# New values in one batch per sequence, V gathers paced by the V projection, and the first output head prepared inside attention

**Profile.** One profiled execution on the slowest core, in us unless ns is written; L12 is line 12 of the kernel. 1 busy time (PEld: TensorE's weight loads), 2 busy tenths in 40 slices (PEclk: granted clock), 3 DMA queues, 4 the chain that ended last, 5 costly groups with the idle time before them and its releaser, 6 DMA issues.

```text
span 1217.6 us, 27691 instructions
## 1 busy us (share of the span) xinstructions
PE 1159.4 (95%) x7946; PEld 1009.8 (83%) x7946; DVE 857.2 (70%) x1865; ACT 818.7 (67%) x1835; POOL 727.7 (60%) x715
## 2 busy tenths in 40 slices
PE   2889999999989999999999999999999799999998
PEld 0466778888868999999999999999999777777775
DVE  5667888888714777787778778777778655654464
ACT  1366778888826888888888888888888622222320
POOL 0257678888850566676676676676677835543311
PEclk9899999999989999999999999999999999999999
DMA  8999846655594899989899989989895777877001
GB/s 335 405 403 355 323 148 197 178 179 169 170 321 106 279 314 326 333 293 329 296 332 295 330 288 322 303 289 326 300 314 184 247 244 249 283 221 219 5 1 69
DMA packets 216289, 312.95 MB, mean 257 GB/s; under 512 B 20420, under 2 KB 176836, under 8 KB 207108
## 3 DMA queue, kind: packets, MB, share of 16 engines
q1 hardware_dynamic: 189090, 224.34, 55.5%
q0 software_dynamic: 26240, 86.79, 21.0%
q10 hardware_dynamic: 866, 0.79, 0.2%
HBM read 265.57 MB, written 46.27 MB: 256 GB/s over the span
## 4 chain that ended last, share of the span: by engine, by line
PE 84%; DVE 4%; issue 4%; DMA 3%; SPq 2%; ACT 2%; POOL 1%; DVEq 0%; ACTq 0%; POOLq 0%
PE o_ps L1097 18%; PE proj_ps L997 18%; PE s_ps L1060 16%; PE acc L1151 12%; PE pt_ps L1075 9%; PE turn_ps L1009 3%; DMA w_sb<-w 2%; PE o_ps L1110 2%; PE l_ps L985 2%; PE acc L1190 2%; DVE wo_lo L1444 2%; SPq L448 1%; PE acc L1181 1%; PE acc L1205 1%; PE o_ps L1083 1%
## 5 line engine op out<-in xcount | busy, mean ns | idle before, releaser
L629 POOL DMA_INDIRECT vt<-vcache,v_now x256 | 293.4, 1146 | 69.4 <-issue 67.5
L1097 PE MATMUL o_ps<-probs_t,vt 128*128 128x128 f32 x2048 | 270.7, 275 | 1.4 <-issue 1.3
L1407 DVE CUSTOM_DVE_ANT_0 probs<-s_ps,mask 128x544 f32<-128x544 f32 x256 | 184.0, 719 | 110.3 <-issue 109.0
L1097 PEld LDWEIGHTS o_ps<-probs_t,vt 128*128 128x128 f32 x2048 | 248.9, 192 | 2.0 <-issue 2.0
L899 ACT ACTIVATE probs_t<-pt_ps 128x512 f32<-128x512 f32 x256 | 152.2, 594 | 72.6 <-PE pt_ps L1075 72.0
L917 ACT ACTIVATE probs<-probs,low 128x544 f32<-128x544 f32 x256 | 190.5, 744 | 0.7 <-DVE low L1407 0.7
L1362 DVE TENSOR_TENSOR k_lo<-kt,k_hi 128x544 fp32r<-128x544 f32 x256 | 188.4, 736 | 1.5 <-ACT k_hi L856 1.5
L639 POOL TENSOR_TENSOR straight<-straight,crossed 128x512 f32<-128x512 f32 x80 | 117.7, 1471 | 97.0 <-DVE sumsq L1328 96.6
L1060 PE MATMUL s_ps<-k_hi,q_hi 128*128 128x288 f32 (+1 forms) x512 | 169.3, 331 | 2.7 <-DVE low L1407 2.5
L856 ACT ACTIVATE k_hi<-kt 128x544 fp32r<-128x544 f32 x256 | 167.4, 655 | 0.0
L997 PE MATMUL proj_ps<-w_hi,x1t_hi 128*128 128x512 f32 x384 | 159.7, 416 | 8.1 <-ACT square L887 5.6
(11 more groups left out here) (130 smaller groups left out, 2308.6 us busy)
## 6 DMA issues: line engine op xcount, KB each, us to landing
kt<-kcache SPq DMA_DIRECT2D x512, 128.0 KB
w_sb<-w SPq DMA_DIRECT2D x33, 1024.0 KB, 11.0
w_raw<-wqkv SPq DMA_DIRECT2D x22, 1024.0 KB, 5.6
qk_scratch<-staged SPq DMA_DIRECT2D x80, 256.0 KB, 2.8
q_raw<-qk_scratch SPq DMA_DIRECT2D x32, 512.0 KB, 4.8
o_scratch<-o_sb POOLq DMA_DIRECT2D x30, 512.0 KB
inv_b<-inv_scratch SPq DMA_DIRECT2D x8, 1920.0 KB, 15.6
o_raw<-o_scratch SPq DMA_DIRECT2D x7, 2048.0 KB, 11.6
```

What stands on the lines that cost most here:

```text
L629: pool.indirect_dma_start(vt[:, k, j], None, vcache.rearrange("r (f n) -> (r f) n", f=HALVES), bass.IndirectOffsetOnAxis(ap=v_now[:, c, f ...
L1097: last = pe.matmul(o_ps[:, h, 0:P], vt[:, f, j, h * D:(h + 1) * D], probs_t[:, n % 2, j * P:(j + 1) * P], start=(j == 0), stop=False)
L1407: dve.tensor_tensor_reduce(probs[:, n % (2 * PER)], scores_ps, mask[:, n // HK % 2], -SCALE, 3e38, ALU.add, ALU.min, low[:, n % 4:n % 4 + 1])\
```

**Timings so far.**

- time, median of three runs: 1216.79 us (1213.91 to 1217.77)
- the profiled execution's own time: 1219.19 us
- its span in the profile: 1217.6 us
- mean granted TensorE clock: 0.989
- PE busy: 1159.4 us, 95% of the span
- DVE, ACT, POOL busy: 857.2, 818.7, 727.7 us
- chain that ended last, share of PE: 84%
- attention's product with cached values, PE L1097: 270.7 us busy, x2048
- one sequence of attention (8 slots) in the steady part: 18.1 us

**Computes.**

```python
B, S, HID = (4, 128, 512)      # here 32 sequences of 32 tokens
D, HQ, HK = (128, 32, 8)
PAGES, PSIZE, NPP = (64, 32, 16)
...
q = _rope(_rmsnorm(q, q_norm_w), pos)
k = _rope(_rmsnorm(k, k_norm_w), pos)
kc = k_cache[block_table].reshape(bsz, L, HK, D)   # L = 512 cached keys
vc = v_cache[block_table].reshape(bsz, L, HK, D)
k_all = jnp.concatenate([kc, k], axis=1)           # and 32 new ones
v_all = jnp.concatenate([vc, v], axis=1)
...
scores = jnp.einsum('bqhd,bkhd->bhqk', q, k_all) * SCALE
scores = jnp.where(valid[:, None, None, :], scores, -1e+30)
probs = jax.nn.softmax(scores, axis=-1)
o = jnp.einsum('bhqk,bkhd->bqhd', probs, v_all)
return jnp.einsum('bse,de->bsd', o.reshape(bsz, seqlen, HQ * D), Wo)
```

**Change tried.** Both halves of a sequence now accumulate side by side in the same PSUM banks (`o_ps[:, h, 0:256]`). The two transposes of `new_p` and the matmuls with the new values are done once per sequence, in its last slots, except in the last sequence, where each half is still done by itself. The transposed `new_p` goes into the buffer of the transposed probabilities instead of a spare part of an output bank. VectorE copies the output in two parts of two banks, one before and one after the score reduction of the same slot. Each of the first 16 gathers of V waits for one more unit of the V projection. The first head's `wo_hi` and `wo_lo` are computed in the last slots of attention, and its `o_hi` ahead of ScalarE's last slot.

```diff
-        new_ps = o_ps[:, PER - 1, P:2 * P]
+        new_ps = pt_ps[0][:, 0:HALVES * P]
...
+        def last_of_all(t, n):
+
+            return isinstance(t, int) and TB * t + n // HK == NB - 1
...
+                        pool.wait_ge(s_square, QK_UNITS + (b * HALVES + f) * NCH + j + 1)
                         gather(b, f, j)
...
-                    pool.wait_ge(s_pvn, k)
+                    pool.wait_ge(s_pvn, TB * t + x // HALVES)
...
-                    if n % PER == 1:
-                        k = TP // PER * t + (n - 2) // PER
-                        act.wait_ge(s_nt, k + 1)
-                        if after_start(k - 1):
-                            act.wait_ge(s_pvn, k - 1)
-                        act.activation(new_t[:, (n - 2) // PER % 2], new_ps, ACT.Copy).then_inc(s_ntc, 1)
+                    b, alone = TB * t + (n - 2) // HK, last_of_all(t, n - 2)
+                    if n % HK == 1 or n % PER == 1 and alone:
+                        f = (n - 2) // PER % HALVES
+                        half = slice(f, f + 1) if alone else slice(0, HALVES)
+                        act.wait_ge(s_nt, TP // PER * t + (n - 2) // PER + 1)
+                        if after_start(b):
+                            act.wait_ge(s_pvn, b)
+                        act.activation(new_t[:, half], new_ps.rearrange("p (f n) -> p f n", f=HALVES)[:, half],
+                                       ACT.Copy).then_inc(s_ntc, 1)
...
+                if n == TP - K_AHEAD:
+                    act.wait_ge(s_qlo, 2 * NB)
+                    act.wait_ge(s_oin[0], 64)
+                    act.activation(wo_hi[:, 0], wo_raw[0][:, 0], ACT.Copy).then_inc(s_wohi, 1)
+                if n == TP:
+                    act.wait_ge(s_o_late, LATE)
+                    act.wait_ge(s_onorm, 2)
+                    act.activation(o_hi[:, 0].rearrange("d (b s) -> d b s", s=SEQ), o_raw[0][:, :, 0:SEQ], ACT.Copy)\
+                       .then_inc(s_ohi, 1)
...
-                if isinstance(h, int) and h == 0:
-                    act.wait_ge(s_o_late, LATE)
...
-            for n in range(HEADS):
+            for n in range(1, HEADS):
...
+                b, alone = TB * ((p - n) // TP) + n // HK, last_of_all((p - n) // TP, n)
+                if n % HK == 0 and after_start(b):
+                    pe.wait_ge(s_ntc, b)
+                elif alone and n % PER == 0:
+                    pe.wait_ge(s_ntc, b + 1)
...
-            def turn_new(k, n):
+            def turn_new(k, p, f):
+
                 pe.wait_ge(s_newp, k + 1)
-                if after_start(k):
-                    pe.wait_ge(s_o, k)
-                pe.transpose(new_ps, new_p[:, n % 2].rearrange("p h s -> p (h s)"), ident)\
+                pe.wait_ge(s_ptc, p)
+                pe.transpose(new_ps[:, f * P:(f + 1) * P], new_p[:, f].rearrange("p h s -> p (h s)"), ident)\
                   .then_inc(s_nt, 1)
 
             def values(p, k, n, arrived):
 
                 f, h = n // PER % UNITS_KEPT, n % PER
+                cols = slice(f % HALVES * P, (f % HALVES + 1) * P)
                 if h == 0:
                     pe.wait_ge(s_v[f], 16 * NCH * arrived)
-                    if after_start(k):
-                        pe.wait_ge(s_o, k)
-                if h == PER - 1:
-                    pe.wait_ge(s_ntc, k + 1)
+                if h % 2 == 0 and f % HALVES == 0 and after_start(k):
+                    pe.wait_ge(s_o, k - 1 + h // 2)
+                if h == 0 and isinstance(k, int) and k == GROUPS - 1:
+                    pe.wait_ge(s_o, k)
                 pe.wait_ge(s_ptc, p + 1)
                 for j in range(NCH):
-                    last = pe.matmul(o_ps[:, h, 0:P], vt[:, f, j, h * D:(h + 1) * D],
-                                     probs_t[:, n % 2, j * P:(j + 1) * P], start=(j == 0), stop=False)
+                    last = pe.matmul(o_ps[:, h, cols], vt[:, f, j, h * D:(h + 1) * D],
+                                     probs_t[:, n % 2, j * P:(j + 1) * P], start=(j == 0 and f % HALVES == 0),
+                                     stop=False, skip_group_check=True)
                 last.then_inc(s_pv, 1)
...
-            def new_values(n, arrived):
-
-                c, f = n // HALVES % 2, n % HALVES
+            def new_values(b, n, arrived, halves):
+
+                c = n // HALVES % 2
+                pe.wait_ge(s_ntc, b + 1 + (halves[0] if len(halves) == 1 else 0))
                 if isinstance(arrived, int) and arrived == 1:
                     pe.wait_ge(s_vfirst[c], 16)
                 else:
                     pe.wait_ge(s_vnew[c], 16 * (arrived - 1))
-                for h in range(PER):
-                    q = slice(SEQ * h, SEQ * h + SEQ)
-                    last = pe.matmul(o_ps[:, h, 0:P], vn[q, c, f, :], new_t[q, n % 2, :], start=False,
-                                     stop=True)
+                for f in halves:
+                    for h in range(PER):
+                        q = slice(SEQ * h, SEQ * h + SEQ)
+                        last = pe.matmul(o_ps[:, h, f * P:(f + 1) * P], vn[q, c, f, :], new_t[q, f, :], start=False,
+                                         stop=True, skip_group_check=True)
                 last.then_inc(s_pvn, 1)
...
-                    if (n - 2) % PER == PER - 1:
-                        turn_new(k + (n - 2) // PER, (n - 2) // PER)
+                    m = (n - 2) // PER
+                    if (n - 2) % PER == PER - 1 and last_of_all(t, n - 2):
+                        turn_new(k + m, p - 2, m % HALVES)
+                    elif (n - 2) % HK == HK - 1:
+                        for f in range(HALVES):
+                            turn_new(k + m - 1 + f, p - 2, f)
                 if do_values:
                     arrived = 2 * t + (n - 3) // (2 * HK) + 1
                     values(p - 3, k + (n - 3) // PER, (n - 3) % TP, arrived)
-                    if (n - 3) % PER == PER - 1:
-                        new_values((n - 3) % TP // PER, arrived)
+                    b, m = TB * t + (n - 3) // HK, (n - 3) % TP // PER
+                    if (n - 3) % PER == PER - 1 and last_of_all(t, n - 3):
+                        new_values(b, m, arrived, (m % HALVES,))
+                    elif (n - 3) % HK == HK - 1:
+                        new_values(b, m, arrived, range(HALVES))
...
-            def keep_o(t, n):
-
-                k = TP // PER * t + n // PER - 1
-                b, f = (n // PER - 1) // HALVES % 2, (n // PER - 1) % HALVES
-                dve.wait_ge(s_pvn, k + 1)
-                if isinstance(k, int) and k == 0:
-                    for c in range(V_RING):
-                        dve.wait_ge(s_vstored[c], 16 * TB * (UNITS - QK_UNITS) // V_RING)
-                done = 2 * t + (n // PER - 1) // (2 * HALVES)
-                if f == 0 and after_start(done):
-                    dve.wait_ge(s_ostored[b], 16 * done)
-                if isinstance(k, int) and k >= HALVES * NORMED and f == 0:
-                    dve.tensor_copy(o_raw[0][:, k // HALVES], o_ps[:, 0, 0:P]).then_inc(s_o_late, 1)
-                dve.tensor_copy(o_sb[:, b, f * PER:(f + 1) * PER], o_ps[:, :, 0:P]).then_inc(s_o, 1)
+            def keep_o(t, n, part):
+
+                s = TB * t + n // HK - 1
+                b, done = (n // HK - 1) % 2, 2 * t + (n // HK - 1) // 2
+                banks = slice(part * PER // 2, (part + 1) * PER // 2)
+                if part == 0:
+                    dve.wait_ge(s_pvn, s + 1)
+                    if isinstance(s, int) and s == 0:
+                        for c in range(V_RING):
+                            dve.wait_ge(s_vstored[c], 16 * TB * (UNITS - QK_UNITS) // V_RING)
+                    if after_start(done):
+                        dve.wait_ge(s_ostored[b], 16 * done)
+                    if isinstance(s, int) and s >= NORMED:
+                        dve.tensor_copy(o_raw[0][:, s], o_ps[:, 0, 0:P]).then_inc(s_o_late, 1)
+                dve.tensor_copy(o_sb[:, b].rearrange("d (f h) n -> d f h n", f=HALVES)[:, :, banks],
+                                o_ps[:, banks, 0:HALVES * P].rearrange("d h (f n) -> d f h n", f=HALVES))\
+                   .then_inc(s_o, 1)
+
+            def keep_last(f):
+
+                dve.wait_ge(s_pvn, NB + f)
+                if f == 0:
+                    dve.wait_ge(s_ostored[1], 16 * (NB // 2 - 1))
+                    dve.tensor_copy(o_raw[0][:, NB - 1], o_ps[:, 0, 0:P]).then_inc(s_o_late, 1)
+                dve.tensor_copy(o_sb[:, 1, f * PER:(f + 1) * PER], o_ps[:, :, f * P:(f + 1) * P]).then_inc(s_o, 1)
...
-                if n % PER == PER - 1 and do_o:
-                    keep_o(t, n)
+                kept = n % HK == PER - 1 and do_o and after_start(p - PER)
+                if kept:
+                    keep_o(t, n, 0)
+                if late and n == TP - 1:
+                    keep_last(0)
                 if do_pair:
                     dve.wait_ge(s_scores, p + 1)
+                    if n % PER == 0 and after_start(p - PER):
```

(16 more changed lines are left out.)

**Outcome.** The kernel now needs 1.8% less time.

The changed kernel takes 1195.12 us (median of four runs, 1194.33 to 1195.86), the kernel before 1217.11 us (median of four, 1213.91 to 1217.77): 22.0 us less (1.8%), a ratio of 0.9824 with a 95% interval of 0.9806 to 0.9843. The profiled execution after has a span of 1193.4 us.

A forecast was written before the change was run, and what follows sets the result against it. The prediction took attention to be bound by TensorE, with hardly a wait between slots. Its terms, 11 + 4.5 + 6.5 = 22 us, gave about 1195; it took 1196 us, range 1189 to 1206.

The forecast's parts named there:

- The batch: 0.35 us a sequence, 11 us: Attention: one visit per sequence for the new values costs about 0.9 us instead of 1.24, saving 0.35 in 31 sequences.
- Both output copies in one slot of VectorE don't hold TensorE up: Attention: the copies lie on either side of the score reduction, so the next scores should still find their PSUM free.
- the way to a slower kernel: Attention: second output copy makes TensorE wait some 0.7 us per sequence, 22 us, giving about 1221; chance of slower 0.04.
- The paced gathers: 3 us of the wait, 1.5 of the clock: V projection: pacing frees the first store; 3 us of TensorE's 5.59 us wait gained, 1.5 more from the slow clock.
- the queue's late issue: V projection: the queue itself issues the first store late, so part of TensorE's 5.59 us wait was expected to stay.
- The first head: 5 us of the wait: End of attention: about 5 us of TensorE's 5.40 us wait for the first head's split go.
- VectorE's low part of that head: End of attention: the first head's low part was expected to still take VectorE 1 to 3 us.
- Its 24 matmuls at the full clock: 1.5 us: Output projection: first head ran 7.49 us, a later one 5.83; without the long idle it gains 1.5 us.

**Why the prediction was right, and where two terms were off.**

The kernel got 22.0 us faster (1217.11 to 1195.12 us), where 22 were forecast. The main cause is attention's batch: with it alone the kernel took 1205.10 us, 11.7 us less than before. TensorE, which is busy nearly all of attention, pays 0.39 us each time it goes from 128-row matmuls to the 32-row ones on the new values and back; the change makes that trip once per sequence instead of twice. With the eight small matmuls put into two visits again, everything else as changed, the kernel took 1207.72 us and attention its old length, 588.1 us against 587.4.

- **The batch: 0.35 us a sequence, 11 us.** Right. The forecast read half of the 0.62 us that a group's new values cost as a fixed price of the visit. It is 0.39 us fixed, and 0.23 for each batch of four matmuls: 2.71 - 2.08 = 0.63 for one batch, 2.94 - 2.08 = 0.86 for two. Attention got 11.3 us shorter (587.4 to 576.1). That the fixed part is the change of shape was a reading and is now shown: with the same eight matmuls over all 128 rows the slot that holds them took 3.86 us, which is a plain slot's 2.08 plus eight products of 0.22 and nothing more. The Trainium skill's page TensorEngine Tiling (Array Packing), section Key Properties, says that a change of the tiling mode, and not of the tile alone, drains TensorE. The trace agrees so far as it can show it: the way in and out of the 32-row shape costs 0.39 us.
- **Both output copies in one slot of VectorE don't hold TensorE up.** Right. The waits of the score matmuls for the reduction sum to 3.5 us after and 2.5 before in the whole kernel, where the way to a slower kernel needed 0.7 us per sequence. The two copies of 0.69 us use time that VectorE had to spare between two reductions.
- **The paced gathers: 3 us of the wait, 1.5 of the clock.** The mechanism was right, and both sizes were too high in these two profiles: the V projection, from the last transpose to the first score, got 3.0 us shorter (44.0 to 41.0) instead of 4.5. TensorE's wait fell by 2.1 us, from 5.59 to 3.46, since the last piece of the first store landed in 3.50 us instead of 5.41. The lower clock behind it gave back 0.8 (72 matmuls took 18.34 us against 19.17). After a wait of 3.46 us the clock still fell: the first matmuls ran 0.23 us apart, and from 1.6 us on eight of them 0.43 apart, near half the pace, which is the lower of the two levels. With the pacing taken out of the changed kernel the wait was 7.2 us, the stretch 44.6 us and the kernel's time 1199.41 us; the medians' 4.3 us are near the forecast 4.5, but they hold what else differed between the runs. The forecast put what stays of the wait down to the queue's late issue. That is about half of it: with the gathers moved four units later the first store landed in some 1.9 us and the first wait fell to 1.6, but a later store then made one of 1.9 us.
- **The first head: 5 us of the wait.** Right; the whole 5.40 us went. The forecast left 1 to 3 us for VectorE's low part of that head, but it ran at 948.83 to 950.05 us, ahead of the last new values at 951.10, because the high part that it needs was rounded before ScalarE's last slot.
- **Its 24 matmuls at the full clock: 1.5 us.** The step that failed is that the rest of the output projection stays as it was. The first head did gain what was forecast: it ran 0.23 us apart from the start, where its slow matmuls had cost 1.6 us before. But TensorE's waits behind it, for the low parts of later heads, grew from 4.8 us in five waits to 6.8 in six; with the first head put back behind attention, all else as changed, they were 4.8 again. A first head that is done sooner finds the next one less ready, as ScalarE and VectorE need some 6 us for each head while GpSimd divides beside them (964.07 to 970.43 us). The projection still got 0.7 us shorter, since the kernel before had a second stretch at the lower clock, behind a wait of 1.89 us at 1083.98, which cost it another 1.6 us and which the changed kernel doesn't have. That relief was in no term of the forecast and is luck as far as the forecast goes; the two other kernels that prepare the first head behind attention had such a stretch too, behind waits of 2.00 and 2.08 us. These three sum to 1.2 us less, and what took the other 0.5 isn't found. The 0.7 is not firm either: over all profiles the projection took 188.4 to 189.2 us with the early first head (190.9 with the 128-row batch) and 189.1 to 191.1 without it.
- **The sum.** The terms of the traces sum to 20.5 us (3.0, 11.3, 5.5 and 0.7) against the 22 forecast. The measured 22.0 holds besides some 1.5 us that no term names. The two spans differ by 3.7 us more ahead of all that was changed, up to the last transpose of the q and k projection (337.9 against 334.2 us). That stretch took 334.0 to 334.4 us in all five profiled kernels with the early first head, and 335.2 to 337.9 in the three without it. Whether the early head has a part in that, or chance, stays open; for the forecast, that part of the hit is luck.

**What to carry to other kernels.**

Where TensorE is the limit, look for matmuls of another shape between its main ones: the trip can cost more than the work done there (0.39 us against 0.23 for one batch here), so gather several of them into one trip, even if the copies behind them then bunch up on an engine with time to spare. Price such a step by differences between slots of the same trace (start to start of a fixed instruction), and split the difference into a price per visit and a price per matmul before counting on the batch. A step that starts sooner and runs faster may find the next one not ready: the removed wait of 5.4 us was gained in full, but of the 1.6 us of the faster first head nothing was left once the heads behind it had waited 2.0 us longer.

**What the runs showed of the hardware.**

- Going from 128-row to 32-row matmuls and back costs TensorE 0.39 us here, 0.20 of it on the way in; a visit of 128-row matmuls costs nothing beyond its matmuls (3.86 us, forecast from the products alone).
- Four 32-row matmuls on four row groups take 0.23 us, about as much as one 128-row product (0.22).
- A wait of 3.46 us of TensorE was followed by 3.3 us at the lower clock level, but only 1.6 us after the work went on (eight matmuls, 347.69 to 350.68 us; granted clock 0.69 from 346 to 350). The length of a wait alone doesn't tell what follows: in the output projections waits of 1.86, 1.88, 1.89, 2.00 and 2.08 us were each followed by matmuls 0.43 us apart, and waits of up to 1.77 by none, but in the V projection a wait of 1.93 us was followed by none either (granted clock 1.00).
- The last piece of the first store of a V unit landed in some 1.9 us where no gather had been issued yet, in 3.50 with the gathers paced (the last one issued 3.8 us before it), and in 5.41 and 6.96 with a gather issued every 1.25 us.
- VectorE's subtraction over 128x512 took 2.74 us beside GpSimd's divisions in the output projection (at 955.36 us) and 0.68 in the same stage once GpSimd had finished (at 1115.81 us).
